# Alternating PSUM pairs, early table requests, and centring on ScalarE for three tiles

## The edit

Five things are changed. The pair of banks of a feed-forward block alternates between successive blocks from the third block on. The odd tiles among the first four of the second normalisation are transposed into bank 1, the even ones still into bank 5, and the wait for the tile before is one tile looser. A new step `table` runs an activation of four columns per partition, Exp or Silu, whose output nobody reads; it stands once ahead of each table change but the first. Tiles 5, 6 and 7 of the third normalisation are centred by an activation on ScalarE, with a scale `rstd` and a bias of minus mean times `rstd` that VectorE writes. The gate and up products of the last attention unit's list are cut in halves, and the lists of the engines are reordered in places.

```diff
+        ln_nmr = sem("ln_nmr")
...
         PE_FIRST = [
-            ("q", 0, (0, 0)), ("ln", 0, ("t", 2, 5)), ("q", 0, (0, 1)), ("q", 0, (1, 0)), ("kv", 0, 0),
-            ("q", 0, (1, 1)), ("kv", 0, 1), ("ln", 0, ("t", 2, 6)), ("q", 0, (2, 0)), ("ln", 0, ("t", 2, 7)),
-            ("q", 0, (2, 1)), ("q", 0, (3, 0)), ("kv", 0, 2), ("kv", 0, 3), ("q", 0, (3, 1)), ("vt", 0, 0),
+            ("q", 0, (0, 0)), ("ln", 0, ("t", 2, 5)), ("q", 0, (0, 1)), ("kv", 0, 0), ("q", 0, (1, 0)),
+            ("q", 0, (1, 1)), ("ln", 0, ("t", 2, 6)), ("q", 0, (2, 0)), ("kv", 0, 1), ("ln", 0, ("t", 2, 7)),
+            ("q", 0, (2, 1)), ("kv", 0, 2), ("q", 0, (3, 0)), ("kv", 0, 3), ("q", 0, (3, 1)), ("vt", 0, 0),
         ]
...
         ACT_FIRST = [
-            ("ln", 0, ("c", 2, 6)), ("ln", 0, ("c", 2, 7)), ("q_out", 0, 0), ("q_out", 0, 1), ("k", 0, 0),
-            ("vT", 0, 0), ("v", 0, 0), ("q_out", 0, 2),
+            ("ln", 0, ("b", 2, 7)), ("ln", 0, ("c", 2, 6)), ("q_out", 0, 0), ("table", 0, 0),
+            ("ln", 0, ("c", 2, 7)), ("q_out", 0, 1), ("k", 0, 0), ("vT", 0, 0), ("v", 0, 0), ("q_out", 0, 2),
         ]
...
             if n == 1 and t < TB:
-                return bank[5]
+                return bank[1 if t % 2 else 5]
...
         PE_A = [
...
-            ("ln", 1, 0), ("t", 1, 2), ("pv", 1, 1), ("t", 1, 3), ("ln", 1, 1), ("ln", 1, 2), ("pv", 1, 2),
+            ("ln", 1, 0), ("t", 1, 2), ("ln", 1, 1), ("pv", 1, 1), ("t", 1, 3), ("ln", 1, 2), ("pv", 1, 2),
...
         ACT_A = [
...
-            ("o", 0, 0), ("norm", 1, 1), ("v", 1, 0), ("s", 1, 2), ("s", 1, 3), ("norm", 1, 2), ("norm", 1, 3),
-            ("gu", 0, 1), ("t", 1, 0), ("t", 1, 1), ("ln", 1, 0), ("t", 1, 2), ("ln", 1, 1), ("t", 1, 3),
+            ("o", 0, 0), ("norm", 1, 1), ("v", 1, 0), ("s", 1, 2), ("s", 1, 3), ("table", 0, 1), ("norm", 1, 2),
+            ("norm", 1, 3), ("t", 1, 0), ("t", 1, 1), ("gu", 0, 1), ("ln", 1, 0), ("t", 1, 2), ("ln", 1, 1),
...
+        ACT_CENTRED = 5
         FIRST_BLOCKS = [(0, 0), (1, 0), (0, 1), (1, 1)]
+
+        def gu_bank(i, b, j):
+
+            first = isinstance(i, int) and (i == 0 or (i, b) == (1, 0))
+            return bank[2 * (b if first else 1 - b) + j]
...
+            def center(t):
+
+                act.wait_ge(ln_nmr, t - ACT_CENTRED + 1)
+                act.wait_ge(ln_tr, 2 * NT + t - 1)
+                act.activation(xn_tmp[:, t % 2, :], x[:, t, :], ACT.Identity, bias=vare[:, t, :],
+                               scale=rstd[:, t, :]).then_inc(ln_xn, 1)
+
+            def table(silu_next):
+
+                act.activation(idle[:], mhalf[:, :, 0], ACT.Silu if silu_next else ACT.Exp)
...
             def ln_center(n, t):
                 dve.wait_ge(ln_rstd, NT * n + t + 1)
+                if n == 2 and t >= ACT_CENTRED:
+
+                    dve.scalar_tensor_tensor(out=vare[:, t, :], in0=mv[:, t, 0:1], scalar=-1.0,
+                                             in1=rstd[:, t, :], op0=ALU.mult, op1=ALU.mult)\
+                       .then_inc(ln_nmr, 1)
+                    return
...
                 elif what == "ln":
                     if b == 1:
 
-                        pe.wait_ge(*((a_min, NT) if t < TB else (a_ptl, NT)))
-                        need(pe, ln_lo, NT + t if t < TB else 0)
+                        if t < TB:
+                            pe.wait_ge(*((a_lo, 4) if t % 2 else (a_min, NT)))
+                        else:
+                            pe.wait_ge(a_ptl, NT)
                     norm(b, [t])
...
-                        if isinstance(i, int) and i == 1:
-                            if b == 0:
-                                continue
-                            pe.wait_ge(f_zd, done)
-                        else:
-                            pe.wait_ge(f_zd, done - 1)
+                        if isinstance(i, int) and i == 1 and b == 0:
+                            continue
+                        pe.wait_ge(f_zd, done - 1)
                         for j in range(2):
-                            gate_up(b, j, i, par, bank[2 * b + j][:], (f_gate, f_up)[j])
+                            gate_up(b, j, i, par, gu_bank(i, b, j)[:], (f_gate, f_up)[j])
```

More of the change, by code:

```diff
@@ L102, in build @@
         mhalf = sb("mhalf", [P, TB, 1])
+        idle = sb("idle", [P, TB])
         small_end = place[0]
@@ L119, in build @@
         ao_lo = sb("ao_lo", [P, NB, SEQ], F32R)
-        idle = sb("idle", [P, TB])
         a_bias = sb("a_bias", [P, 3])
@@ L420, in build @@
             ("norm", 0, (1, 3)), ("norm", 0, (2, 0)), ("w", 0, 6), ("s", 0, (2, 0)), ("w", 0, 7), ("w", 0, 8),
[1 row of a table removed]
[L422 to L425, removed]
[2 rows of a table added]
+            ("norm", 0, (2, 3)), ("w", 2, 0), ("s", 0, (3, 0)), ("q_out", 1, 1), ("norm", 0, (3, 0)),
+            ("s", 0, (3, 1)), ("norm", 0, (3, 1)), ("t", 0, (2, 0)), ("w", 2, 1), ("norm", 0, (3, 2)),
+            ("t", 0, (2, 1)), ("s", 0, (3, 2)), ("q_out", 1, 2), ("s", 0, (3, 3)), ("t", 0, (2, 2)),
             ("norm", 0, (3, 3)),
@@ L429, in build @@
         DVE_ZERO = [
-            ("scale", 0, (0, 0)), ("s", 0, (0, 0)), ("scale", 0, (0, 1)), ("q_out", 0, 3), ("s", 0, (0, 1)),
+            ("q_out", 0, 3), ("scale", 0, (0, 0)), ("s", 0, (0, 0)), ("scale", 0, (0, 1)), ("s", 0, (0, 1)),
             ("scale", 0, (0, 2)), ("s", 0, (0, 2)), ("scale", 0, (0, 3)), ("k_rot", 1, 0), ("s", 0, (0, 3)),
@@ L469, in build @@
             ("s", 0, (1, 3)), ("norm", 0, (1, 2)), ("norm", 0, (1, 3)), ("norm", 0, (2, 0)), ("s", 0, (2, 0)),
[2 rows of a table removed]
+            ("ln", 0, ("c", 3, 2)), ("t", 0, (1, 0)), ("t", 0, (1, 1)), ("s", 0, (2, 1)), ("s", 0, (2, 2)),
+            ("norm", 0, (2, 1)), ("norm", 0, (2, 2)), ("norm", 0, (2, 3)), ("pv", 0, (1, 1)), ("s", 0, (2, 3)),
             ("ln", 0, ("c", 3, 3)), ("s", 0, (3, 0)), ("s", 0, (3, 1)), ("norm", 0, (3, 0)), ("gu", 0, 1),
@@ L557, in build @@
         PE_A = [
-            ("warm", 0, 4), ("warm", 0, 4), ("warm", 0, 16), ("ln", 0, 0), ("ln", 0, 1), ("ln", 0, 2),
+            ("warm", 0, 16), ("warm", 0, 4), ("warm", 0, 4), ("ln", 0, 0), ("ln", 0, 1), ("ln", 0, 2),
             ("warm", 0, 4), ("warm", 0, 4), ("ln", 0, 3), ("qkv", 0, 0), ("qkv", 0, 1), ("qkv", 0, 2),
[1 row of a table removed]
[1 row of a table added]
             ("s", 0, 2), ("ln", 0, 6), ("s", 0, 3), ("ln", 0, 7), ("v", 0, 0), ("qkv", 1, 0), ("qkv", 1, 1),
[1 row of a table removed]
[1 row of a table added]
             ("pv", 0, 1), ("t", 0, 3), ("v", 1, 0), ("pv", 0, 2), ("pv", 0, 3), ("s", 1, 2), ("s", 1, 3),
             ("y", 0, 0), ("y", 0, 1), ("y", 0, 2), ("y", 0, 3), ("t", 1, 0), ("t", 1, 1), ("pv", 1, 0),
[1 row of a table removed]
[1 row of a table added]
             ("pv", 1, 3), ("ln", 1, 3), ("y", 1, 0), ("y", 1, 1), ("y", 1, 2), ("gu", 0, 0), ("y", 1, 3),
@@ L573, in build @@
             ("pow", 0, 0), ("pow", 0, 1), ("pow", 0, 2), ("pow", 0, 3), ("aw", 0, 0), ("aw", 0, 1),
[L574 to L577, removed]
[3 rows of a table added]
+            ("pow", 1, 3), ("pow", 1, 4), ("pow", 1, 5), ("pow", 1, 6), ("pow", 1, 7),
         ]
@@ L603, in build @@
             ("t", 0, 2), ("t", 0, 3), ("rec", 1, 1), ("s", 1, 2), ("s", 1, 3), ("o", 0, 0), ("rec", 1, 2),
[5 rows of a table removed]
-            ("center", 1, 4), ("var", 1, 5), ("y", 1, 3), ("var", 1, 6), ("bn", 1, 7), ("var", 1, 7),
-            ("center", 1, 5), ("ln", 1, 4), ("center", 1, 6), ("z", 0, 0), ("center", 1, 7), ("ln", 1, 5),
-            ("ln", 1, 6), ("ln", 1, 7),
[2 rows of a table added]
+            ("center", 1, 0), ("center", 1, 1), ("bn", 1, 3), ("t", 1, 1), ("center", 1, 2), ("var", 1, 3),
[3 rows of a table added]
+            ("var", 1, 7), ("center", 1, 5), ("ln", 1, 4), ("center", 1, 6), ("z", 0, 0), ("center", 1, 7),
+            ("ln", 1, 5), ("ln", 1, 6), ("ln", 1, 7),
         ]
         f_steps = NB * NI + NT
+        ACT_CENTRED = 5
         FIRST_BLOCKS = [(0, 0), (1, 0), (0, 1), (1, 1)]
+        def gu_bank(i, b, j):
+            first = isinstance(i, int) and (i == 0 or (i, b) == (1, 0))
+            return bank[2 * (b if first else 1 - b) + j]
         @block.gpsimd
@@ L765, in run_a @@
                     act.wait_ge(f_gate, 1)
-                    silu(0, 0)
+                    silu(0, 0, 0)
+                elif what == "table":
+                    table(t)
                 elif what == "qk":
@@ L794, in run_a, with silu @@
                     act.activation(ao_hi[:, b, :], a_pv_bank(b)[:], ACT.Copy).then_inc(a_oh, 1)
-            def silu(slot, b):
-                act.activation(f_sil[:, slot, :], bank[2 * b][:], ACT.Silu, scale=1.0 / 128.0)\
+            def silu(slot, i, b):
+                act.activation(f_sil[:, slot, :], gu_bank(i, b, 0)[:], ACT.Silu, scale=1.0 / 128.0)\
                    .then_inc(f_silu, 1)
@@ L807, in ffn, with block @@
             def ffn(n):
-                def block(p, slot, b, ups=None, weights=None):
```

(62 more changed lines are left out.)

## The computation

```python
x = x + attn_a(layernorm(x), Wqkv, bqkv, Wo, bo)       # (2, 512, 512), head width 128
x = x + ffn(layernorm(x), w_gate, w_up, w_down)
x = x + attn_b(layernorm(x), wq, wk, wv, wo)           # 32 heads, 8 key/value heads, width 128
x = x + ffn(layernorm(x), w_gate, w_up, w_down)

def layernorm(x): return (x - mean(x)) / sqrt(var(x) + 1e-5)

def ffn(x):                                            # 512 -> 1376 -> 512
    xf = x / 128
    inter = silu(xf @ w_gate.T) * (xf @ w_up.T)
    inter_q = trunc(clip(inter * 128, -128, 127))
    return trunc(clip((inter_q @ w_down.T) * 128, -128, 127))

def attn_b(h):                                         # causal, with rotary tables and key scaling
    q, k, v = heads(h @ wq.T), heads(h @ wk.T), heads(h @ wv.T)
    q, k = rope(q), rope(k)
    s = q @ repeat(k, 4).T / sqrt(128) * scale + causal
    return merge(softmax(s) @ repeat(v, 4)) @ wo.T
```

## Baseline

| | |
|---|---|
| time, median of 3 runs | 1167.38 us (1167.37 to 1168.48) |
| the profiled execution's own time | 1168.56 us |
| its span | 1166.6 us |
| TensorE products busy | 1142.9 us (98%) |
| VectorE busy | 847.2 us (73%) |
| ScalarE busy | 660.8 us (57%) |
| GpSimd busy | 453.8 us (39%) |
| TensorE in the chain that ended last | 90% |

### One profiled run, no edit

How to read it: one execution, slowest core, us unless ns; L and a number is a source line. 1 busy time by engine, 2 the same in 40 slices (tenths; PEclk the granted TensorE clock), 3 DMA queues, 4 the chain that set the end, 5 groups by cost and what they waited for, 6 DMA issues and landing times.

```text
span 1166.6 us, 18746 instructions
## 1 busy us (share of the span) xinstructions
PE 1142.9 (98%) x5682; PEld 951.6 (82%) x5682; DVE 847.2 (73%) x1998; ACT 660.8 (57%) x1493; POOL 453.8 (39%) x378
## 2 busy tenths in 40 slices
PE   8899999989999999999999999999999999999998
PEld 7678888768888888888888888888888887788886
DVE  7687766987767677677777776767777787767755
ACT  4644342337666766665756765766666677444421
POOL 4424443554333433432632532343343251244422
PEclk9999999999999999999999999999999999999999
DMA  5102211101101100110200110110110010022101
GB/s 176 46 28 82 67 57 39 46 10 46 37 11 37 46 10 18 45 27 0 63 27 0 45 36 9 36 45 9 36 36 18 10 55 1 28 82 80 36 19 55
DMA packets 24665, 45.22 MB, mean 39 GB/s; under 512 B 2864, under 2 KB 3120, under 8 KB 24624
## 3 DMA queue, kind: packets, MB, share of 16 engines
q1 hardware_dynamic: 23760, 43.40, 12.2%
q10 hardware_dynamic: 864, 1.31, 0.3%
HBM read 42.60 MB, written 2.10 MB: 38 GB/s over the span
## 4 chain that ended last, share of the span: by engine, by line
PE 90%; DVE 6%; issue 1%; POOL 1%; ACT 1%; DMA 0%; POOLq 0%; DVEq 0%; ACTq 0%
PE bank L1214 18%; PE bank L1216 18%; PE bank L1215 18%; PE bank L1222 16%; PE bank L1225 8%; PE bank L1466 6%; PE bank L1371 2%; PE bank L1370 2%; DVE xn_tmp L956 1%; PE bank L1235 1%; DVE stats L950 1%; PE bank L1442 1%; DVE xn_lo L962 1%; POOL rstd L638 1%; DVE f_off L1025 1%
## 5 line engine op out<-in xcount | busy, mean ns | idle before, releaser
L899 ACT ACTIVATE prob<-prob,nmax 128x128 f32<-128x128 f32 (+3 forms) x256 | 142.7, 557 | 65.9 <-DVE nmax L1174 65.7
L697 POOL TENSOR_TENSOR rq_cos<-rq_cos,rq_sin 128x512 f32<-128x512 f32 x64 | 82.7, 1293 | 202.7 <-DVE rq_sin L1153 202.6
L650 POOL TENSOR_TENSOR f_val<-f_val,f_sgn 128x512 f32<-128x512 f32 x59 | 76.3, 1294 | 183.5 <-DVE f_val L1030 183.5
L846 ACT ACTIVATE prob<-prob,rec 128x128 f32<-128x128 f32 (+3 forms) x256 | 137.4, 553 | 4.3 <-DVE rec L1198 4.2
L1214 PE MATMUL bank<-xn_hi,wgu_lo 128*128 128x512 f32 x352 | 137.6, 391 | 1.9 <-DVE f_z L1013 1.9
L1182 DVE TENSOR_TENSOR pt_lo<-bank,pt_hi 128x512 fp32r<-128x512 f32 x160 | 109.9, 688 | 40.7 <-ACT pt_hi L908 39.8
L908 ACT ACTIVATE pt_hi<-bank 128x512 fp32r<-128x512 f32 x160 | 94.4, 590 | 79.0 <-PE bank L1466 78.9
L1216 PE MATMUL bank<-xn_hi,wgu_hi 128*128 128x512 f32 x352 | 137.1, 389 | 0.0
L1215 PE MATMUL bank<-xn_lo,wgu_hi 128*128 128x512 f32 x352 | 137.0, 389 | 0.0
L1214 PE MATMUL bank<-xn_hi,wq_lo 128*128 128x512 f32 x256 | 105.1, 411 | 0.8 <-DVE xn_lo L962 0.8
L1174 DVE CUSTOM_DVE_ANT_0 prob<-bank,tab_m 128x256 f32<-128x256 f32 (+2 forms) x192 | 104.6, 545 | 0.3 <-issue 0.3
(11 more groups left out here) (147 smaller groups left out, 2938.5 us busy)
## 6 DMA issues: line engine op xcount, KB each, us to landing
raw<-weights SPq DMA_DIRECT2D x149, 256.0 KB, 2.7
out<-x SPq DMA_DIRECT2D x7, 256.0 KB, 2.0
x<-x ACTq DMA_DIRECT2D x4, 256.0 KB, 5.6
x<-x SPq DMA_DIRECT2D x4, 256.0 KB, 5.5
tab_q<-rope SPq DMA_DIRECT2D x1, 512.0 KB, 3.9
tab_m<-masks SPq DMA_DIRECT2D x1, 384.0 KB, 4.4
raw<-weights ACTq DMA_DIRECT2D x1, 256.0 KB, 6.0
a_bo<-bo SPq DMA_DIRECT2D x1, 256.0 KB, 7.7
```

Source lines behind the costliest of these rows:

```text
L697: pool.tensor_tensor(rq_cos[:, h % 2, :], rq_cos[:, h % 2, :], rq_sin[:, h % 2, :], ALU.add).then_inc(q_sum, 1)
L846: act.activation(prob[k % 2][:, h, 0:w], prob[k % 2][:, h, 0:w], ACT.Copy, scale=rec[:, k, h:h + 1]).then_inc(norm_done, 1)
L899: act.activation(prob[k % 2][:, h, 0:w], prob[k % 2][:, h, 0:w], ACT.Exp, bias=nmax[:, k, h:h + 1], scale=-1.0, accum_out=esum[:, k, h:h + ...
```

## Timing with the edit

About level: a run takes 0.48% less time than it did.

The kernel after takes 1161.41 us, median of 6 runs (1160.65 to 1162.99), against 1167.38 us before (1167.01 to 1168.48): 6.0 us less, ratio 0.9952 with a 95% interval of 0.994 to 0.9963. The fastest runs on record of the two kernels lie 4.8 us apart (1165.43 against 1160.65 us). The profiled executions differ by more, 1166.6 against 1159.1 us of span. TensorE's busy time fell too, from 1142.9 to 1138.1 us, with the same 5682 products; the mean granted clock was 0.994 in the trace before and 0.999 in this one, so the products took longer before.

What follows compares the result with a forecast made beforehand. TensorE was taken as the bound, busy 1142.9 of 1166.6 us, so only its gaps and slow stretches could be won. Terms summed to minus 6.8 us, less 0.8 for returning waits: 1161.4 us, range 1158.0 to 1165.0.

Steps and rivals of the forecast that it cites:

- Bank pairs: Gate and up products of the second token half, two feed-forward stages: alternating pairs cover the waits for f_z, minus 1.8 us.
- The second bank in the second normalisation: Each tile's transposes wait until the last tile has left bank 5, 1.5 us; two banks end this, minus 1.3 us.
- The Exp table load and the slow clock behind it: Third stage's start: load asked for earlier falls into ScalarE's idle time, minus 1.3 us; slow clock goes too, minus 1.0.
- Centring on ScalarE: Three tiles' centring leaves VectorE ahead of the last xn_lo: minus 0.8 us, and 0.3 of the waits for xn_tmp.
- The lists: Reordered lists of the last attention unit: may give 0.3 us.
- The discount: 0.8 us taken off the summed gain of 6.8 us, for gains that come back as other waits.
- The strongest way to the other side: Bias step and early Silu load lengthen gaps, bringing a further slow stretch of clock: 1170 us; chance of slower 0.03.
- the extra hop: The new bias step's added hop from GpSimd over VectorE to ScalarE, feared to lengthen gaps; no separate size.
- The early Silu loads: Silu table load asked for early, feared to delay the last probabilities and lengthen gaps; no separate size.

## Afterwards

### Why the prediction was right, and where its terms were off

The forecast was 1161.4 us against 1161.41 measured, and in the main the gain came as forecast, from shorter waits of TensorE. But the total fitted better than its parts did.

**The main cause.** TensorE has the same products to do and waits less in front of them: two waits of 0.94 us for the gated product f_z are gone, one of 0.77 us for a low part ahead of the third stage is gone, the one for the row minimum fell from 1.85 to 1.06 us, and the transposes of the second normalisation's third tile start 1.6 us sooner. With the table requests, the alternating pairs, the second bank and the centring on ScalarE all taken back and the reordered lists kept, the kernel took 1168.63 us instead of 1161.41: these four parts carry 7.2 us (6.7 by the fastest runs). The lists alone cost 1.2 to 1.5 us against the kernel before (1168.63 against 1167.15 to 1167.38), and the difference is the measured 6.0 us. No run has the four parts with the old lists, so their worth is shown in the company of the new ones only. A part of the 6.0 us is the draw of the clock: over all runs the medians are 5.4 us apart (1167.2 and 1161.8), and the fastest runs 4.8.

**Bank pairs, forecast 1.8 us: right.** Two waits of 0.94 us for f_z came back when the pairs did, and the kernel took 1163.17 us, 1.8 more by the medians and 2.3 by the fastest runs. The trace gives 1.24 us for one of them: the product behind the wait started 1.10 us later than in a row and took 0.08 us longer.

**The second bank in the second normalisation, forecast 1.3 us: right in size, wrong in picture.** I wrote that the wait of 1.5 us ends. It is still there, with the low part of the first tile instead of the second as its releaser, and the third tile's transposes follow the first's after 4.11 instead of 5.72 us. What I left out is what releases them next: the reordered list has VectorE centre the third tile ahead of that low part, and the centring took 1.62 us beside GpSimd instead of 0.54. From the first tile's transposes to a late product of the first attention's output it took 10.82 us with one bank and 9.17 with two, and with two the same 9.14 and 9.15 us in executions where the clock was down to 0.77 or 0.74. With the second bank taken back the kernel took 1164.64 us, 3.2 more by the medians and 1.6 by the fastest runs; in the traces 1.65 us of the distance lies here, and the rest is a slow stretch of the clock at 5 to 15 us, on lists that both kernels share, and a long instruction of VectorE behind 260 us, which a second trace of the kernel after shows as well.

**The Exp table load and the slow clock behind it, forecast 1.3 + 1.0 us: this is the step that failed.** With the requests taken back the kernel took 1162.34 us, only 0.9 more (1.4 by the fastest runs). The load of 1.28 us did leave the chain, but the row minimum behind it now starts while GpSimd is at work on qT_lo and takes 0.93 us instead of 0.28, so that the wait only fell from 1.84 to 1.06 us. Also, the slow clock does not belong to that gap as I had it: of the eight traced executions, of all the kernels here, the stretch stood in five, among them two whose wait of TensorE was as short as in the kernel after (1.05 and 1.03 us, with the pairs or the centring taken back), and it was absent in both traces of the kernel after and with one bank in the second normalisation. Where it appeared it cost 0.4 to 0.9 us from there to the last unit, not 1.5: with the requests taken back, two later waits of 0.39 and 0.31 us went as it came. Whether a shorter gap makes it rarer, eight traces don't settle.

The traces of the kernel before and the kernel after also differ by luck: their spans are 7.5 us apart, while the medians are 6.0 apart. Some 1.05 us of it is a slow stretch at 5 to 15 us: so much did one cost the kernel with the second bank taken back, whose lists there are those of the kernel after. That the kernel before can run without it was not traced. 1.2 us is the slow stretch at 260 us together with an instruction of VectorE, a row minimum, that took 1.39 us where it may take 0.27. That length varies from one execution of the same program to the next: in a second trace of the kernel after it was 1.40 us.

The row minimum behind the first exponential reads two operands in SBUF, and so does GpSimd's subtraction. The Trainium skill, SBUF — State Buffer, section "Who interferes with whom", says that a VectorE instruction with two SBUF inputs contends with a GpSimd instruction that reads SBUF, and that the one issued second is blocked until the other is done. The trace agrees: the minimum of 0.93 us began 0.49 us after GpSimd's instruction and ended 0.15 us behind its end, and the one of 0.28 us began after it was over. Near ties are another matter: at 258 us GpSimd's instruction is the first by 0.04 us in the trace, and it was the long one (1.46 us, against 1.29 when the minimum was the long one), so the order of two starts that close does not tell who waits.

**Centring on ScalarE, forecast 1.1 us: right (1162.43 us with it taken back, 1.0 more by the medians and 1.6 by the fastest runs), by other waits than I named.** The wait of tile 5 grew from 0.71 to 1.29 us, because the one-column bias step on VectorE took 1.23 us beside GpSimd, and 0.16 without it, and ScalarE's centring of 0.81 us follows it. I had put 0.6 us on each centring on VectorE; beside GpSimd two of the three took 1.50 and 1.63 us. The longer wait is paid back by one of 0.87 us for vT, which stands only in the two kernels that centre on VectorE with the new lists, and not in the kernel before. So a part of this gain makes good what the lists lose.

**The lists, forecast 0.3 us less for those of the last attention unit: not borne out.** No run has these alone. All reordered lists together, with the halved products, are slower by 0.14% (interval 0.05 to 0.23%). The kernel after also has a wait of 1.3 us in front of transposes at 1001 us that the kernel before lacks; in its place that one waited 0.7 us for o_hi there.

**The discount.** I had taken off 0.8 us for gains that come back as waits. The table load and its clock gave 1.4 us less than forecast (0.9 against 2.3) and the lists 1.5 less (a loss of 1.2 against a gain of 0.3), while taking back the second bank cost 3.2 us by the medians, 1.9 more than forecast; by the fastest runs it is only 0.3 more. So that the terms come out at the forecast total is in part luck. The hit to the hundredth is luck: the same program ran between 1160.65 and 1163.05 us.

**The strongest way to the other side** had both its pieces in part: the extra hop did lengthen one gap, by 0.6 us, and it brought no slow stretch in either trace of the kernel after. The early Silu loads lengthened no wait: behind them TensorE has listed waits of 0.25 us at 49.24 and 1.34 us at 1001.11 us, and both are as long with the loads taken back.

### What to carry to other kernels

When TensorE is the bound, price each part of a change by the wait that ends last on TensorE, and look at what the freed instruction will then collide with: a load of 1.28 us off the chain shortened TensorE's wait by 0.8 us, because the next VectorE instruction landed beside GpSimd. Lists reordered around a change belong to it; taken alone they can be slower, and a part taken back alone is judged in the company of lists made for it. Where single executions differ in granted clock by more than the effect, compare positions of the same instruction in two traces, piece by piece, and not the spans.

### What the runs showed of the hardware that was not expected

- The mean granted clock differs between executions of one program: 0.995 to 0.999 for the kernel after, with times of 1163.05 down to 1160.65 us. A wait of TensorE of 1.05 us had a slow stretch behind it in one kernel's trace, and one of 1.06 us had none in that of another. Runs of the kernel before fell in three groups whose middles are 1.2 to 1.6 us apart, with mean clocks from 0.998 down to 0.994. The eight traces, of kernels that differ, show such a stretch at 5 to 15 us twice, at 50 to 60 us five times and at 255 to 270 us five times.
- Two instructions that start 0.03 to 0.04 us apart on VectorE and GpSimd can be settled either way: VectorE's took 0.27 us and GpSimd's 1.46 in one execution, 1.40 and 1.29 in another of the same program, and TensorE's work up to the last unit took 1.1 us longer (691.54 against 690.45 us).
- A slow stretch can be free: with two banks in the second normalisation 9.14 and 9.15 us with it, 9.17 us without, where TensorE waits for VectorE later in the same stretch.
- An instruction of VectorE on one column took 1.23 us beside GpSimd and 0.16 us alone, and one of 512 columns 1.62 against 0.54 us.
- The exponential started 0.01 us after the table load of 1.28 us ended (254.80 and 254.81 us with the requests taken back). The Trainium skill, ScalarE: Activation LUTs, section "What ACT_TABLE_LOAD costs", adds a drain of about 1.38 us to the same load of 1.283 us. No such time stands in this trace behind the load, and ahead of it ScalarE's last instruction ended 0.02 us before the load began.
